# Down projection with the last half chunk's high and low parts stacked into one product

### What does this kernel compute?

```python
def fp4_linear(x, w):
    xq = fp4_quant_dequant(x)
    wq = fp4_quant_dequant(w)
    return jnp.einsum('bsk,nk->bsn', xq, wq)
gate = fp4_linear(x, w_gate)      # 256 -> 704
y = fp4_linear(x, w_up)           # 256 -> 704
h = jax.nn.silu(gate) * y
return fp4_linear(h, w_down)      # 704 -> 256
```

### What does the change do?

The transposed sixth chunk is now the last 128 hidden channels (576 to 703), so its partitions 64 to 127 hold the half chunk. ACT copies the high part of both halves. DVE then writes the low part of the half chunk over partitions 0 to 63 of the same tile. The weights of the half chunk stand twice, on both halves of the partitions, in their high and in their low part. The sixth chunk therefore takes two matmuls instead of three (17 a tile): (low, high) by the high weights and (low, high) by the low weights, the second of which also holds low by low. For this, `h_low` makes two DVE instructions of one for the fifth and sixth chunk, the one-time preparation of the weights has two more instructions on ACT and two more on DVE, and the zero padding is dropped.

```diff
@@ -53,7 +53,7 @@
     NF = F // BLOCK
     FULL = F // P
     REST = F - FULL * P
-    assert (T, KC, FC) == (4, 2, 6) and 512 < F <= 768
+    assert (T, KC, FC) == (4, 2, 6) and 512 < F <= 768 and 2 * REST == P
 
     x_tiles = x.rearrange("b (t p) d -> b p t d", p=P)
     out_tiles = out.rearrange("b (t p) d -> b t p d", p=P)
@@ -138,7 +138,7 @@
         SILU, H, Y, MAG = range(4)
         hq = sb("hq", [P, 2, FP])
         hqT_h = sb("hqT_h", [P, 2, FC, P], F32R)
-        hqT_l = sb("hqT_l", [P, 2, FC, P], F32R)
+        hqT_l = sb("hqT_l", [P, 2, FULL, P], F32R)
         hamax = sb("hamax", [P, 2, NF])
         hscale = sb("hscale", [P, 2, NF])
         hinv = sb("hinv", [P, 2, NF])
@@ -246,6 +246,12 @@
         def per_block(ap):
             return ap[:, :, None].to_broadcast([ap.shape[0], ap.shape[1], BLOCK])
 
+        def chunk(rows_of_f, c_):
+
+            if c_ < FULL:
+                return rows_of_f[:, c_ * P:(c_ + 1) * P]
+            return rows_of_f[:, F - P:F]
+
         def w_blocks(i, ap):
             return blocks(ap) if i < 2 else ap.rearrange("p (r n k) -> p r n k", r=KC, k=BLOCK)
 
@@ -464,7 +470,6 @@
             pool.memset(neg_half[:, :], -0.5).then_inc(consts_ready, 1)
             pool.memset(ident[:, :], 0.0).then_inc(ident_made, 1)
             pool.memset(head_mask[:, :, :], HEAD**-0.5).then_inc(mask_made, 1)
-            pool.memset(wd_rows[:, :, F:FP], 0.0).then_inc(pads_zero, 1)
             pool.wait_ge(ident_made, 1)
             pool.affine_select(out=ident[:, :], in_=ident[:, :], compare_op=ALU.not_equal, fill=1.0, base=0,
                                pattern=[[-1, P]], channel_multiplier=1).then_inc(ident_made, 1)
@@ -509,10 +514,6 @@
                 pool.wait_ge(w_amax, i + 1)
                 pool.tensor_scalar(wscale[:, i, 0:nb], wamax[:, i, 0:nb], (1 - NUDGE) / 6, FLOOR, ALU.mult, ALU.max
                                    ).then_inc(w_dscale, 1)
-
-            def zero_pads():
-                pool.wait_ge(wgu_ps, 8)
-                pool.memset(hq[:, :, F:FP], 0.0).then_inc(pads_zero, 1)
 
             w_scaled(0)
             power1(0)
@@ -543,7 +544,6 @@
             power1(2)
             q_norm(1, 0)
             h_scaled(0, 0)
-            zero_pads()
             h_dequant(0, 0)
             h_scaled(0, 1)
             q_norm(1, 1)
@@ -788,7 +788,13 @@
 
             def wd_turned(i):
                 act.wait_ge(wd_ps, i + 1)
-                act.activation(flat(wd_h[:, 2 * i:2 * i + 2, :]), ps_d[:, :], ACT.Copy).then_inc(wd_hi, 1)
+                if 2 * i + 1 < FULL:
+                    ins = act.activation(flat(wd_h[:, 2 * i:2 * i + 2, :]), ps_d[:, :], ACT.Copy)
+                else:
+                    act.activation(wd_h[:, 2 * i, :], ps_d[:, 0:D], ACT.Copy)
+                    act.activation(wd_h[0:REST, FULL, :], ps_d[REST:P, D:2 * D], ACT.Copy)
+                    ins = act.activation(wd_h[REST:P, FULL, :], ps_d[REST:P, D:2 * D], ACT.Copy)
+                ins.then_inc(wd_hi, 1)
 
             c_tanh_half()
             w_magnitude(0)
@@ -1172,9 +1178,13 @@
             def h_low(b, t, i):
                 dve.wait_ge(hqT_hi[i], T * b + t + 1)
                 reuse(dve, d_ps, T * b + t - 1)
-                c0, c1 = (0, 4) if i == 0 else (4, FC)
-                dve.tensor_tensor(flat(hqT_l[:, t % 2, c0:c1, :]), ps_t[:, i, 0:(c1 - c0) * P],
-                                  flat(hqT_h[:, t % 2, c0:c1, :]), ALU.subtract).then_inc(hqT_done[i], 1)
+                c0, c1 = (0, 4) if i == 0 else (4, FULL)
+                ins = dve.tensor_tensor(flat(hqT_l[:, t % 2, c0:c1, :]), ps_t[:, i, 0:(c1 - c0) * P],
+                                        flat(hqT_h[:, t % 2, c0:c1, :]), ALU.subtract)
+                if i:
+                    ins = dve.tensor_tensor(hqT_h[0:REST, t % 2, FULL, :], ps_t[REST:P, i, P:2 * P],
+                                            hqT_h[REST:P, t % 2, FULL, :], ALU.subtract)
+                ins.then_inc(hqT_done[i], 1)
 
             def down_gate(b, t):
                 dve.wait_ge(gb_loaded, 16 * (b + 1))
@@ -1195,7 +1205,7 @@
                 nb = W_SIZE[i] // BLOCK
                 loaded, count = ((gate_loaded, 32), (up_loaded, 32), (down_loaded, 16))[i]
                 dve.wait_ge(loaded, count)
-                dve.wait_ge(pads_zero, 3)
+                dve.wait_ge(pads_zero, 2)
                 dve.tensor_reduce(wamax[:, i, 0:nb], W_ROWS[i], AX.X, ALU.max, apply_absolute_value=True
                                   ).then_inc(w_amax, 1)
 
@@ -1228,8 +1238,15 @@
 
             def wd_low(i):
                 dve.wait_ge(wd_hi, i + 1)
-                dve.tensor_tensor(flat(wd_l[:, 2 * i:2 * i + 2, :]), ps_d[:, :], flat(wd_h[:, 2 * i:2 * i + 2, :]),
-                                  ALU.subtract).then_inc(wd_done, 1)
+                if 2 * i + 1 < FULL:
+                    ins = dve.tensor_tensor(flat(wd_l[:, 2 * i:2 * i + 2, :]), ps_d[:, :],
+                                            flat(wd_h[:, 2 * i:2 * i + 2, :]), ALU.subtract)
+                else:
+                    dve.tensor_tensor(wd_l[:, 2 * i, :], ps_d[:, 0:D], wd_h[:, 2 * i, :], ALU.subtract)
+                    for r0 in (0, REST):
+                        ins = dve.tensor_tensor(wd_l[r0:r0 + REST, FULL, :], ps_d[REST:P, D:2 * D],
+                                                wd_h[REST:P, FULL, :], ALU.subtract)
+                ins.then_inc(wd_done, 1)
 
             def key_units():
 
@@ -1727,7 +1744,7 @@
             def turn_hidden(b, t, i):
                 pe.wait_ge(h_hq, T * b + t + 1)
                 for c_ in (range(4), range(4, FC))[i]:
-                    last = turn(ps_t[:, i, (c_ % 4) * P:(c_ % 4 + 1) * P], hq[:, t % 2, c_ * P:(c_ + 1) * P])
+                    last = turn(ps_t[:, i, (c_ % 4) * P:(c_ % 4 + 1) * P], chunk(hq[:, t % 2, :], c_))
                 last.then_inc(hqT_ps[i], 1)
 
             def down(b, t):
@@ -1866,7 +1886,7 @@
                 for c_ in (2 * i, 2 * i + 1):
                     for r in range(KC):
                         o = (c_ % 2) * D + r * P
-                        last = turn(ps_d[:, o:o + P], wd_rows[:, r, c_ * P:(c_ + 1) * P])
+                        last = turn(ps_d[:, o:o + P], chunk(wd_rows[:, r, :], c_))
                 last.then_inc(wd_ps, 1)
 
             pe.wait_ge(ident_made, 2)
```

More of the change, by code:

```diff
@@ L149, in adaln_block @@
         wp_rows = sb("wp_rows", [P, KC, D])
-        wd_rows = sb("wd_rows", [P, KC, FP])
+        wd_rows = sb("wd_rows", [P, KC, F])
         wd_abs = sb("wd_abs", [P, KC * F])
@@ L256, in adaln_block @@
         W_SIZE = (WN, WN, KC * F)
-        W_ROWS = (blocks(wg_rows), blocks(wu_rows), wd_rows[:, :, 0:F].rearrange("p r (n k) -> p r n k", k=BLOCK))
+        W_ROWS = (blocks(wg_rows), blocks(wu_rows), wd_rows[:, :, :].rearrange("p r (n k) -> p r n k", k=BLOCK))
         def gu_piece_home(w, f):
@@ L343, in _ @@
                          ).then_inc(bias_loaded, 16)
-            sp.dma_start(wd_rows[:, :, 0:F], w_down.rearrange("(r p) k -> p r k", p=P)).then_inc(down_loaded, 16)
+            sp.dma_start(wd_rows[:, :, :], w_down.rearrange("(r p) k -> p r k", p=P)).then_inc(down_loaded, 16)
             sp.wait_ge(mod_sb, 2)
@@ L1737, in down @@
                         pe.wait_ge(hqT_done[c_ // 4], T * b + t + 1)
-                    hi, lo = hqT_h[:, t % 2, c_, :], hqT_l[:, t % 2, c_, :]
+                    hi = hqT_h[:, t % 2, c_, :]
                     pe.matmul(ps_d[:, 0:D], hi, wd_h[:, c_, :], start=(c_ == 0), stop=False)
-                    pe.matmul(ps_d[:, 0:D], hi, wd_l[:, c_, :], start=False, stop=False)
-                    last = pe.matmul(ps_d[:, 0:D], lo, wd_h[:, c_, :], start=False, stop=(c_ == FC - 1))
+                    if c_ < FULL:
+                        pe.matmul(ps_d[:, 0:D], hi, wd_l[:, c_, :], start=False, stop=False)
+                        pe.matmul(ps_d[:, 0:D], hqT_l[:, t % 2, c_, :], wd_h[:, c_, :], start=False, stop=False)
+                    else:
+                        last = pe.matmul(ps_d[:, 0:D], hi, wd_l[:, c_, :], start=False, stop=True)
                 last.then_inc(d_ps, 1)
```

### Where does the old version spend its time?

How to read it: one execution, slowest core, us unless ns; L and a number is a source line. 1 busy time by engine, 2 the same in 40 slices (tenths; PEclk the granted TensorE clock), 3 DMA queues, 4 the chain that set the end, 5 groups by cost and what they waited for, 6 DMA issues and landing times.

```text
span 442.0 us, 7516 instructions
## 1 busy us (share of the span) xinstructions
PE 404.2 (91%) x2392; PEld 353.4 (80%) x2392; DVE 382.3 (86%) x755; ACT 248.6 (56%) x415; POOL 275.0 (62%) x232
## 2 busy tenths in 40 slices
PE   6887779998999999999999999999999799979965
PEld 5746558887888989888889898889788788867864
DVE  3959978899998999999999998998899988985772
ACT  1644276675658674677466747675757654432331
POOL 1776666556574666666566767675847775663444
PEclk9698798999999999999999999999999989988989
DMA  7801101100030003100210012001200100100012
GB/s 214 281 0 68 43 2 47 50 0 2 2 110 32 3 1 107 50 13 1 78 64 12 0 47 95 12 0 47 77 30 0 40 20 2 48 1 0 1 36 71
DMA packets 17303, 18.90 MB, mean 43 GB/s; under 512 B 3696, under 2 KB 15480, under 8 KB 17280
## 3 DMA queue, kind: packets, MB, share of 16 engines
q1 hardware_dynamic: 17280, 18.61, 12.9%
HBM read 14.37 MB, written 4.24 MB: 42 GB/s over the span
## 4 chain that ended last, share of the span: by engine, by line
DVE 34%; PE 23%; issue 16%; POOL 10%; DMA 9%; ACT 5%; SPq 1%; DVEq 1%; POOLq 0%; ACTq 0%
DVE ffn L1169 5%; PE ps_gu L1625 4%; DMA x_in<-in_L_attn_x 4%; DMA rep<-mod_rows 4%; PE ps_gu L1627 4%; PE ps_gu L1626 4%; DVE ffn L1150 3%; DVE hqT_l L1176 3%; POOL x_res L414 3%; PE ps_t L1619 2%; DVE bn L1099 2%; DVE hamax L1154 2%; DVE late L1093 2%; PE ps_o L1664 2%; POOL x_quant L434 2%
## 5 line engine op out<-in xcount | busy, mean ns | idle before, releaser
L453 POOL TENSOR_TENSOR hq<-ffn,hscale 128x704 f32<-128x704 f32 x32 | 45.1, 1409 | 63.5 <-DVE ffn L1169 63.5
L1625 PE MATMUL ps_gu<-wgu_h,xT_h 128*128 128x512 f32 (+1 forms) x192 | 77.2, 402 | 2.5 <-DVE ffn L1150 1.3
L1627 PE MATMUL ps_gu<-wgu_h,xT_l 128*128 128x512 f32 (+1 forms) x192 | 72.3, 377 | 0.0
L1626 PE MATMUL ps_gu<-wgu_l,xT_h 128*128 128x512 f32 (+1 forms) x192 | 72.1, 376 | 0.0
L1739 PE MATMUL ps_d<-wd_h,hqT_h 128*128 128x256 f32 x192 | 58.7, 306 | 2.3 <-DVE down_g L1183 2.3
L447 POOL TENSOR_TENSOR ffn<-ffn,hinv 128x704 f32<-128x704 f32 x32 | 47.1, 1472 | 18.7 <-DVE hinv L1163 18.7
L1169 DVE SCALAR_TENSOR_TENSOR ffn<-ffn 128x704 f32<-128x704 f32 x64 | 56.6, 886 | 0.5
L1741 PE MATMUL ps_d<-wd_h,hqT_l 128*128 128x256 f32 x192 | 55.4, 289 | 0.0
L1740 PE MATMUL ps_d<-wd_l,hqT_h 128*128 128x256 f32 x192 | 55.4, 289 | 0.0
L749 ACT ACTIVATE hqT_h<-ps_t 128x512 fp32r<-128x512 f32 (+1 forms) x64 | 29.8, 486 | 29.2 <-PE ps_t L1619 29.2
L739 ACT ACTIVATE ffn<-ps_gu 128x704 f32<-128x704 f32 x32 | 24.3, 760 | 38.5 <-PE ps_gu L1627 38.4
(11 more groups left out here) (168 smaller groups left out, 1093.0 us busy)
## 6 DMA issues: line engine op xcount, KB each, us to landing
x_in<-in_L_attn_x SPq DMA_DIRECT2D x8, 512.0 KB, 3.5
rep<-mod_rows SPq DMA_DIRECT2D x8, 512.0 KB, 3.7
out<-late SPq DMA_DIRECT2D x32, 128.0 KB, 2.0
late<-in_L_wmod SPq DMA_DIRECT2D x1, 1024.0 KB, 9.5
rep_gb<-mod_rows SPq DMA_DIRECT2D x8, 128.0 KB, 3.1
w_rows<-in_L_attn_w_qkv SPq DMA_DIRECT2D x1, 768.0 KB, 7.1
wd_rows<-in_L_ffn_w_down SPq DMA_DIRECT2D x1, 704.0 KB, 8.3
ffn<-in_L_ffn_w_gate SPq DMA_DIRECT2D x1, 640.0 KB, 5.3
```

The source lines that it names most:

```text
L453: pool.tensor_tensor(blocks(hq[:, t % 2, 0:F]), blocks(ffn[:, t % 2, Y, :]), per_block(hscale[:, t % 2, :]), ALU.mult).then_inc(h_hq, 1)
L1625: pe.matmul(dst, lh, rh, start=(i == 0), stop=False)
L1626: pe.matmul(dst, lh, rl, start=False, stop=False)
L1627: last = pe.matmul(dst, ll, rh, start=False, stop=(i == n - 1))
```

### How fast was the old version?

| | before |
|---|---|
| time, median of 3 | 441.93 us |
| the profiled execution: its time, its span | 443.71 us, 442.0 us |
| mean granted PE clock | 0.961 |
| busy: PE, DVE | 404.2 us (91%), 382.3 us (86%) |
| busy: POOL, ACT | 275.0 us (62%), 248.6 us (56%) |
| chain of waits over the whole span: DVE, PE, issue, POOL | 34%, 23%, 16%, 10% |
| down projection's matmuls | 3 x 192 |

### Did it help?

The edit cost 1.7% of the run time.

The changed kernel takes 449.90 us (median of 4 runs, 448.87 to 450.94) where the kernel before took 442.56 us in its 4 runs. The ratio is 1.0173, with a 95% interval from 1.0121 to 1.0224. It is slower by more than 1%. The direction is the one that was forecast, but the time lies above the upper end of the range, 449.0 us. The profiled execution took 448.87 us with a span of 447.2 us.

What follows compares the result with a forecast made beforehand. The prediction took DVE to bound the middle of the span, with PE also almost full. DVE's 4.8 us, less PE's 1.9, plus 0.5 for weights gave 3.4, cut to 2.6 us more: 444.5 us, range 440.0 to 449.0.

Steps and rivals of the forecast that it cites:

- DVE's time, and not PE's, decides the steady pace: Mid-span, the chain of waits runs almost wholly over DVE; PE stands in it for a few us per sample.
- The cost of the step on DVE: Splitting the subtraction: two instructions take 562 ns instead of 414, plus a 50 ns gap; about 0.2 us a tile, 6.4 over 32.
- That the DVE cost counts nearly whole in the steady part: In mid-span, about 24 of 32 tiles, DVE's added 0.2 us a tile counts nearly whole: 4.8 us; elsewhere partly hidden.
- PE's saving at 1.9 us: One down matmul fewer in each of 32 tiles saves 3.8 us, of which perhaps half, 1.9 us, counts.
- the prediction's opening sentence: Early statement on the whole change: it gives work back to PE and takes it from DVE; no size.
- The way to the other side: Rival: PE sets the pace, DVE has room in its waits; 3.8 us comes off, 438.1 us. Over 1% faster: chance 0.10.
- the 0.5 us for the weights' preparation: One-time preparation of the weights: adds 0.5 us once.
- The discount of a fifth for slack: On the summed 3.4 us: about a fifth taken off for slack between the engines, leaving some 2.6 us more.

### Why was the prediction wrong in size?

- **The main cause.** The changed kernel is 7.3 us slower (449.90 against 442.56 us, ratio 1.0173) because the new DVE subtraction on 64 partitions reads from partition 64 while its neighbours start at partition 0, and DVE then stops overlapping its instructions in three places a tile. With that one instruction reading from partition 0 and everything else of the change in place, the kernel took 442.19 us (ratio to the kernel before 0.9990, interval 0.9961 to 1.0019). With the kernel before and a subtraction split so that its second part starts at partition 64, it took 450.59 us (1.0178), although the down projection kept its 18 matmuls and its old weights.
- **DVE's time, and not PE's, decides the steady pace: right.** One spare DVE reduction a tile that no engine waits for, 0.32 us from start to start, cost 5.3 us by the ratio (1.0119, interval 1.0059 to 1.0180). In the steady part a sample (four tiles, an eighth of the tokens) went from 46.26 to 47.09 us.
- **The cost of the step on DVE: this is the step that failed.** The prediction took 0.2 us a tile: two instructions of 281 ns for one of 414, with a gap of 50 ns that no row showed. The durations were right, 293 ns for the odd one somewhat longer than the 281 taken (the other: 282). But durations are not what counts on an engine whose instructions overlap. Before, each instruction around the subtraction started 0.08 us ahead of the recorded end of the one in front. In one tile, from the start of the subtraction to the start of the reduction that comes third behind it (`xamax`, behind the two `kmax`), it was 1.52 us before and 1.94 us after: 0.42 us, twice the forecast; the average of twelve tiles is about 0.40. With the read moved to partition 0 it was 1.59 us. So 0.07 us is the price of a further instruction, and 0.35 us that of the lost overlap, about 0.12 us in each of three places.
- **That the DVE cost counts nearly whole in the steady part: also off, the other way.** Of 4 x 0.42 = 1.68 us a sample at most, 1.04 us arrived (46.26 to 47.30 us); of the spare reduction's 1.28 us, 0.83. In both about two thirds count. The reading behind the step, a chain of waits almost wholly over DVE in the middle of the span, does not hold: from 216 to 262 us in the kernel before the chain holds 20.1 us of DVE, 9.0 of issue, 7.0 of DMA, 5.0 of GpSimd, 2.4 of PE and 1.8 of ACT. The part that does not count went less into DVE's named waits (6.6 us in three samples before, 6.4 after) than into shorter instructions: the twelve that write `x_quant`, every second of them beside an instruction of GpSimd, lasted 10.8 us before and 10.0 after. For the 24 tiles that the prediction counted as steady, 0.26 us each is 6.2 us, where it had 4.8.
- **PE's saving at 1.9 us: wrong, nothing of it shows.** That the matmul saves 0.12 us and not 0.28 us was right. But with one matmul fewer a tile and nothing else changed the kernel took 442.41 us (0.9992, interval 0.9967 to 1.0018), and with six fewer 442.17 us (0.9971, interval 0.9940 to 1.0001). PE showed 68.84 us busy in 70 us, but a matmul's record covers 0.28 us where the next can start after 0.12, so a pause of up to 0.16 us does not show as idle. With six fewer, its waits in three samples rose from 1.9 to 7.7 us, most of it for DVE and GpSimd, and the sample stayed at 46.2 us. (PE loses matmuls and DVE gets instructions; the prediction's opening sentence puts it the other way round, its terms do not.)
- **The way to the other side, PE setting the pace with 438.1 us:** the same two runs rule it out.
- **The small terms.** No row stood behind the 0.5 us for the weights' preparation, and no run shows them: with the preparation, the split subtraction and the 17 products in place and only the read moved, the kernel was no slower than before (0.9990). Less a fifth, 3.4 us is 2.7 and not 2.6, which changes nothing.
- **The sum.** The direction was right for part of its reason: DVE pays, and its time counts. The forecast of 2.6 us more became 7.3 us, since the DVE term was too small by the lost overlap and a credit of 1.9 us was taken that PE did not give. The discount of a fifth for slack was too small for what did not arrive, a third. The median lies 0.9 us above the range.

The Trainium skill, page "VectorE: DVE Perf Modes", section "Two Vector instructions with no wait between them", has the mechanism as a model: an instruction is held until the earlier ones have finished when one of its inputs starts in another group of 32 partitions than the first input from the same memory (SBUF or PSUM) in the last instruction that read it, or its output in another than the last output into that memory. The trace agrees: the overlap was missing in front of the odd instruction and behind it, and in one tile again 3.8 us later, at the first instruction that read PSUM, while instructions in between, which use SBUF alone, still overlapped by 0.09 us.

Two things stay open. In the changed kernel the odd instruction writes from partition 0 as its neighbours do, so it is the start of its reads that costs; whether the read from PSUM or the one from SBUF alone would do it, and what a write that starts elsewhere costs by itself, was not tried. And what takes up the last third of DVE's added time is located only in part: in the changed kernel 0.8 us of about 1.6 us in three samples lie in the `x_quant` instructions.

### What carries over to other kernels?

On an engine that paces a kernel, cost a change by the distance from start to start in the timeline, not by durations, and look at the instructions behind it as well: here 0.07 us more for splitting one instruction in two that start at partition 0, and 0.42 us more when the second reads from partition 64. Before stacking half tiles on the partitions to save a matmul, see which engine does the moving, and whether its operands can start where its neighbours' do. An engine that shows 98% busy may still have room: taking 6 of 18 matmuls from each tile's down projection moved the time by 0.3% (interval 0.6% to none).

### What did the runs show of the hardware that was not expected?

- An instruction of 64 x 128 elements lasted 272 ns when it read from partition 0 and 293 ns when it read from partition 64, and in front of it and behind it 0.08 us of overlap turned into a gap of 0.02 to 0.03 us.
- The effect reaches past the neighbour. It returned 3.8 us later, at the next instruction that read PSUM. Over twelve tiles, 35 more instructions than before started without overlap, three a tile.
- Two DVE instructions of 128 columns on all partitions cost just 0.06 us more from start to start than one of 256 columns (0.39 against 0.33 us), though their durations add up to 0.15 us more.
